# A transformer layer on 8 cores: loads of the second and third FFN weight matrix issued by ScalarE instead of SP

**Profiler page.** How to read it: one execution, slowest core, us unless ns; L and a number is a source line. 1 busy time by engine, 2 the same in 40 slices (tenths; PEclk the granted TensorE clock), 3 DMA queues, 4 the chain that set the end, 5 groups by cost and what they waited for, 6 DMA issues and landing times.

```text
span 4663.9 us, 66317 instructions; the slowest of 8 cores (4630.7 to 4663.9 us)
## 1 busy us (share of the span) xinstructions
PE 3942.0 (85%) x22921; PEld 1982.7 (43%) x23343; DVE 1810.5 (39%) x3592; ACT 1712.1 (37%) x3151; POOL 483.5 (10%) x812
## 2 busy tenths in 40 slices
PE   0006899989998999989998999989998999999788
PEld 0002444444445444444444444444444444444344
DVE  6330513561146403562146403561146404560343
ACT  2345415432263315431263315431363316440122
POOL 3860000000000000000000000000000000000000
PEclk6558999999999999999999999999999999999898
DMA  7887665856432253324332353325332353325232
GB/s 233 249 247 175 127 151 129 182 139 179 166 136 100 99 213 127 118 96 181 138 143 100 113 199 117 127 89 188 145 131 96 123 199 122 121 96 181 90 126 91
DMA packets 96648, 674.29 MB, mean 145 GB/s; under 512 B 11590, under 2 KB 11848, under 8 KB 28104
## 3 DMA queue, kind: packets, MB, share of 16 engines
q0 software_dynamic: 74880, 543.79, 37.0%
q1 hardware_dynamic: 21448, 126.23, 8.3%
HBM read 664.29 MB, written 79.17 MB: 159 GB/s over the span
## 4 chain that ended last, share of the span: by engine, by line
PE 63%; DVE 10%; DMA 8%; ACT 6%; DVEq 6%; issue 5%; ACTq 2%; SPq 0%; POOL 0%; POOLq 0%
PE psD L1008 19%; PE psD L1223 12%; PE psD L702 7%; PE psD L596 4%; PE psD L1310 3%; PE psY L1327 2%; PE psD L1139 2%; DMA ring<-s_wd 2%; PE psX L1327 2%; DVE z L1249 2%; PE psD L614 2%; PE psY L208 2%; PE psX L208 2%; DMA s_wg<-qo 1%; DMA s_wu<-qo 1%
## 5 line engine op out<-in xcount | busy, mean ns | idle before, releaser
L1223 PE MATMUL psD<-ring,yqf 128*128 128x512 bf16 x3959 | 929.5, 383 | 11.4 <-ACT yqf L222 1.5
L1223 PEld LDWEIGHTS psD<-ring,yqf 128*128 128x128 bf16 x4096 | 393.8, 99 | 432.1 <-issue 24.1
L702 PE MATMUL psD<-ff,ring 128*128 128x512 bf16 x2105 | 478.9, 380 | 6.8 <-DVE B L901 2.6
L1008 PE MATMUL psD<-ff,ring 128*128 128x512 bf16 x2008 | 460.8, 379 | 2.1
L596 PE MATMUL psD<-h,ring 128*128 128x512 bf16 x1517 | 367.8, 387 | 9.3 <-DMA ring<-w_v 4.4
L1020 ACT ACTIVATE hid<-psD,b1b 128x512 bf16<-128x512 f32 x128 | 88.0, 687 | 733.5 <-PE psD L1008 686.9
L1236 ACT ACTIVATE tslc<-psD,ystat 128x512 bf16<-128x512 f32 x256 | 176.0, 687 | 401.3 <-PE psD L1223 399.9
L702 PEld LDWEIGHTS psD<-ff,ring 128*128 128x128 bf16 x2176 | 209.2, 97 | 244.8 <-issue 7.3
L1008 PEld LDWEIGHTS psD<-ff,ring 128*128 128x128 bf16 x2048 | 200.3, 98 | 241.7
L1249 DVE SCALAR_TENSOR_TENSOR z<-psD,ystat,tslc 128x512 bf16<-128x512 f32 x256 | 191.9, 750 | 231.7 <-PE psD L1223 207.3
L345 PE MATMUL psD<-wqa,onesf 128*1 128x1 f32 x6 | 0.6, 163 | 288.8 <-DVE wqa L387 288.8
(11 more groups left out here) (278 smaller groups left out, 5429.5 us busy)
## 6 DMA issues: line engine op xcount, KB each, us to landing
ring<-s_wf POOLq DMA_DIRECT2D x120, 1024.0 KB, 6.3
ring<-s_fir POOLq DMA_DIRECT2D x71, 1024.0 KB, 5.7
ring<-s_wg POOLq DMA_DIRECT2D x64, 1024.0 KB, 5.1
ring<-s_wu POOLq DMA_DIRECT2D x64, 1024.0 KB, 5.3
ring<-s_wd POOLq DMA_DIRECT2D x64, 1024.0 KB, 6.5
x<-x SPq DMA_DIRECT2D x16, 2048.0 KB, 11.3
ring<-s_cv POOLq DMA_DIRECT2D x24, 1024.0 KB, 6.2
wsl<-w_g SPq DMA_DIRECT2D x8, 2048.0 KB, 30.9
```

What stands on the lines that cost most here:

```text
L702: i = e.matmul(ps[b][:, :], chunk(sl, g % 32), ff[:, m * FW + off:m * FW + off + TP], start=(j in (0, 31)), stop=(j in (30, 33)))
L1008: i = e.matmul(ps[b][:, :], chunk(sl, k), part(k), start=(k == 0), stop=(k == 31))
L1223: i = e.matmul(ps[b][:, :], yqf[it % 2][:, k * 512 + t2 * 128:k * 512 + t2 * 128 + 128], sl[:, k * 512:(k + 1) * 512], start=(k == 0), sto ...
```

**Starting point.**

| | before |
|---|---|
| time, median of 3 runs | 4656.51 us (4651.87 to 4825.76) |
| profiled execution | 4665.57 us, span of its slowest core 4663.9 us |
| TensorE matmul busy | 3942.0 us, 85% of the span |
| ScalarE, VectorE, GpSimd busy | 1712.1, 1810.5, 483.5 us |
| HBM read, written by that core | 664.29 MB, 79.17 MB |
| first projection matmul on the chain that ended last | 384.67 us |

**Computes.**

```python
def _weight_quant(w):
    scale = 1.0 / jnp.clip(jnp.mean(jnp.abs(w)), 1e-05)
    wq = jnp.clip(jnp.round(w * scale), -1.0, 1.0) / scale
    return w + jax.lax.stop_gradient(wq - w)

gate = jax.nn.silu(_bitlinear(x, w_gate))
up = _bitlinear(x, w_up)
return _bitlinear(gate * up, w_down)
```

**Modification.** The loads of matrices 1 and 2 are now issued by ScalarE, in its own queue; SP's loop keeps only the stores. ScalarE issues the load into the buffer of unit g - 1 right behind the sign of unit g, and the last of a matrix behind its own sign. The first matrix is loaded by SP as before. The semaphore of a load is now that of its buffer with the count of its matrix, so that it doesn't depend on the engine that issues it.

```diff
+    def load_w(e, wi, u):
+        s["wq_in"].table[wi, u] = (u, wi + 1)
+        e.dma_start(wsl[u][:, :], slot(w_hbm["gud"[wi]], u)).then_inc(s["wq_in"].sems[u], 16)
...
         for g, (wi, key, u) in enumerate(units):
             w.wait_ge(*s["wq_q"].at(g))
             e.dma_start(slot(s_w[key], u), qo[g % 2][:, :]).then_inc(*s["wq_out"].mark(g, slot=g % 2))
-            if wi < 2:
-                load_w(wi + 1, u)
...
                 e.activation(qo[g % 2][:, :], wsl[units[g][2]][:, :], AF.Sign, bias=epsb[:, 3:4], scale=1.0
                              ).then_inc(*s["wq_q"].mark(g))
+
+                if wi < 2 and g > 8 * wi:
+                    w.wait_ge(*s["wq_q"].at(g - 1))
+                    load_w(e, wi + 1, units[g - 1][2])
+            if wi < 2:
+                w.wait_ge(*s["wq_q"].at(8 * wi + 7))
+                load_w(e, wi + 1, units[8 * wi + 7][2])
```

More of the change, by code:

```diff
@@ L287, in load @@
             n += 1
-        def load_w(wi, u):
-            e.dma_start(wsl[u][:, :], slot(w_hbm["gud"[wi]], u)).then_inc(*s["wq_in"].mark(wi, u, slot=u))
         sp_x(e, w, 0)
@@ L303, in sp_pre @@
         for u in WORD[:6]:
-            load_w(0, u)
+            load_w(e, 0, u)
         w.wait_ge(*s["h_tok"].at(0, NC - 1))
-        load_w(0, WORD[6])
+        load_w(e, 0, WORD[6])
         for c in range(NC):
             w.wait_ge(*s["full" + XY[c]].at("h", 0, c))
-        load_w(0, WORD[7])
+        load_w(e, 0, WORD[7])
         for g, (wi, key, u) in enumerate(units):
```

**Effect.** The kernel needs nearly the same time, 0.25% less.

| | before | after |
|---|---|---|
| median of 15 runs each | 4656.51 us | 4641.95 us |
| after / before | | 0.9975, 95% interval 0.9966 to 0.9985 (7 to 16 us less) |
| profiled execution; span of its slowest core | 4665.57; 4663.9 us | 4647.46; 4645.8 us |
| first projection matmul on that core | 384.67 us | 365.64 us |

The account below looks back on a forecast made before the run. The prediction took both preamble stretches as bound by the DMA engines and the tiles by TensorE. Half of about 13 us idle DMA time was taken as won: 4656.5 - 6.5 = 4650 us, range 4622 to 4684 us.

Parts of the forecast that it names:

- The stretches are bound by the DMA engines, and only their idle time can be won: Preamble, two store-and-load stretches: DMA engines 95% and 100% busy; about 13 us idle can be won, half taken as won.
- 13 us of idle time: DMA time left idle in the two preamble stretches: 4 us, 7 us and 2.5 us, if the queues fill every hole.
- A store no longer waits behind loads, and the signs come sooner: Preamble stretches: with two queues, stores no longer stand behind 2 MB loads in SP's queue, 22.0 us to landing.
- the prediction's next step: Preamble stretches: next matrix completes when its last load lands; bytes ahead stay 16 MB loads, 8 MB stores, and FIR stores.
- The tiles pass it on unchanged: Tiles after the preamble: bound by TensorE, they pass the 6.5 us preamble gain on unchanged.
- The sum, 4656.5 - 6.5: Whole kernel: time before less half of the 13 us idle DMA time gives 4650 us.
- The loads start one sign later, which takes a few us back: Preamble stretches: loads are issued one sign later than before, a loss of a few us.
- The way to a slower kernel: GpSimd in the preamble: slower FIR stores add about 50 us over some 14 steps, 23.0 us free; about 4683 us.
- the prediction's bad case: GpSimd's FIR stores in the preamble: a third queue stretches their landing from 14.9 us by half, to 22.4 us.
- the 23.0 us that GpSimd had waited for ScalarE: Before the tiles' first loads: GpSimd's wait for ScalarE, 23.0 us of its about 50 us delay counted as free.

**Why the prediction was right, and where its sum fell short.**

**The main cause.** The change makes the kernel 0.25% faster (ratio 0.9975, interval 0.9966 to 0.9985, 7 to 16 us; the medians of all runs are 4656.5 and 4642.0 us) because two queues leave the DMA engines less idle while one weight matrix is stored and the next is loaded. This happens twice in the preamble; a stretch is counted from one matrix's rescale (VectorE scales it in place) to the next one's. The engines' idle time fell from 4.3 and 4.0 us to 1.1 and 1.4 us in the two stretches, nearly all of it in the last 12 us before the last load lands; 1.2 and 0.9 us of GpSimd's FIR stores moved out of them; and the stretches became 5.9 and 7.0 us shorter (means of eight cores in one profiled execution). A smaller part, 2.9 us, came as a side effect in the third stage, from the third matrix's rescale to the first projection. With one queue and the changed order of the loads, the kernel took 1.0005 of the time before (0.9991 to 1.0019): the order is not the cause, the queue is. Why one queue leaves the engines idle at the end of a stretch stays open.

**The stretches are bound by the DMA engines, and only their idle time can be won.** Right, and it is what kept the forecast near the truth. The prediction read 13 us of idle time from one core and took half, 6.5 us, as won. Won were 3.2 + 2.6 = 5.8 us. That the two are so close is partly luck. Of the 13 us, 4 us lay before the first sign had ended, where the DMA engines had nothing to do in either kernel; and of what could be filled, 8.3 us in the mean over the cores, 70% was won and not half, a share for which no row had given a value. The Trainium skill, "DMA: Bandwidth & Descriptors", section "Issuing engines are not separate DMA queues", says that DMAs issued by several engines run on the same 16 DMA engines and interleave, and that more issuers save only issue time. The traces agree on the first: 25.17 MB of loads and stores took 85.9 us of DMA time in one queue and 84.5 us in two. They don't on the second: the idle time that was won lies in the last 12 us of a stretch, while the last load had been issued 23.5 us before its landing (first stretch, slowest core).

**A store no longer waits behind loads, and the signs come sooner.** Only a little: a sign's store landed after 18.8 instead of 22.0 us, while the DMA engines stayed busy for 95% and more, and the first matrix's signs ended 80.0 instead of 86.5 us after its rescale began (slowest cores). With one queue and the changed order the signs came sooner too (the last one 32.9 instead of 24.6 us before the last load landed), and no time was won. This agrees with the prediction's next step, that the next matrix is complete only when its last load lands.

**The tiles pass it on unchanged.** Right: the span behind the first projection is 4268.4 us before and 4267.9 us after.

**The sum, 4656.5 - 6.5.** The size is where it fell short: 4650 was forecast, 4642.0 measured, within the range. The sum had the idle time alone. Missing were the FIR stores that left the stretches (11.7 to 10.5 and 10.3 to 9.4 us, together 2.1 us), the third stage (2.9 us), and load and store packets that took 1.4 and 3.3 us less; how much of this last term belongs to the change is open, since kernels with the same stretches differ by as much from one execution to the next. Against the kernel with one queue and the changed order, the first projection came 11.3 us sooner, and not 17.0 us as against the profiled execution of the kernel before.

**The loads start one sign later, which takes a few us back.** Not seen: with that order alone and one queue, nothing measurable was lost.

**The way to a slower kernel: GpSimd's FIR stores land later, its steps fall behind, and the tiles start later.** The first half happened and the second did not. The landing rose from 14.9 to 18.0 us (the prediction's bad case had 22.4), GpSimd's first tile load moved from 333.8 to 345.5 us in the mean, and the 23.0 us that GpSimd had waited for ScalarE were used up. Against the kernel before this cost nothing. There, these tile loads ran beside the third matrix's stores, which then took 8.9 us to land, and the signs waited for them. Held back by an explicit wait in the kernel before, the loads let a store land in 3.9 us, and the third stage shrank from 55.9 to 51.0 us, with a timed ratio of 0.9989 (0.9976 to 1.0003). When 13 of the 17 FIR steps were left out of the changed kernel, so that GpSimd was early again, the stage was back at 56.2 us. The wait that was to make the kernel slower put two groups of transfers in a better order by accident. Perhaps it put them a little too late, which no run tested alone: in the changed kernel the tile loads begin 36.2 us after the third rescale and the stage takes 53.0 us, with the explicit wait they begin after 34.4 us and it takes 51.0 us.

**What to carry to other kernels.**

Where the DMA engines are busy for 95% and more, as here, what the second queue won was mainly idle time that one queue had left, about 3 us in 100. Before splitting a queue, read it from the DMA share over all cores, and cut the stretch finely: idle time ahead of the first transfer can't be filled, and all that could be filled stood at the stretch's end. Slack that a rival engine loses is a cost only if what it releases is needed at once: ask what its early transfers compete with. A transfer that the next stage needs later can hold up the stores on which this stage waits, and issuing it after them may be faster (here 4.9 us of 55.9 in the stage).

**What the runs showed that was not expected.**

GpSimd's build of one half matrix took 9.29 us by itself and 23.86 us when it fell on VectorE's rescale of a matrix, as the timeline of the kernel after shows (the rescale began at 314.04 us):

```profile
307.02 23.86 POOL L272 TENSOR_SCALAR dgb<-k_ident,firw 128x128 bf16<-128x128 bf16 x16 [3.61 <-DMA s_fir<-dgb]
...
333.20 9.29 POOL L272 TENSOR_SCALAR dgb<-k_ident,firw 128x128 bf16<-128x128 bf16 x16
```

In the kernel before GpSimd had finished by its third rescale; so of the 28.6 us by which its last FIR store was issued later (314.44 to 343.02 us on the two slowest cores), 14.6 us are this clash; GpSimd's waits for its own FIR stores, 28.4 us before and 42.4 us after, make up the other 14.0. The Trainium skill, "SBUF — State Buffer", section "SBUF: two separate sides", tells of one port pair that GpSimd and certain VectorE instructions (those in a two-port mode or with two SBUF inputs) lock for a whole instruction, while the other waits. The 16 instructions' time, more than doubled, agrees, though no run here names the port or the rescale's mode.

Also not expected: cores of one execution differ by up to 8.6 us in the same stretch of the kernel before (109.9 to 118.5 us), more than the whole effect in it. With the slowest core alone, no cause could have been told apart here.
